# Eight-head mLSTM in a vision tower on Trainium2: the order of steps within a pair on TensorE and VectorE

## The edit

Only calls change places, within a pair. On TensorE `turn_back(p)` moves ahead of `turn(p+2)` and `keys(p+1)`, and `output(p)` ahead of `up(p+2)`. On VectorE `normalise(p)` moves ahead of `forget(p+1)`, `gated(p)` ahead of `decay(p+1)` and `keys(p+1)`, and `add(p)` ahead of `conv(p+2)`. The small pieces (`bits.step`, `rest.gather`, `settle(0)`) keep their place at the end of the pair, so that they now follow the convolution directly.

```diff
@@ -667,13 +667,14 @@
                     attend(p)
                     if more:
                         queries(p + 1)
-                        if p + 2 < NP:
-                            turn(p + 2)
-                        keys(p + 1)
                     turn_back(p)
                     if p + 2 < NP:
+                        turn(p + 2)
+                    if more:
+                        keys(p + 1)
+                    output(p)
+                    if p + 2 < NP:
                         up(p + 2)
-                    output(p)
                     if p == 3:
                         pe.wait_ge(c_k, 2 * p + 4)
                         bits.totals(pe)
@@ -908,18 +909,18 @@
                     if more:
                         values(p + 1)
                     variances(p)
+                    normalise(p)
                     if more:
                         forget(p + 1)
-                    normalise(p)
+                    gated(p)
                     if more:
                         decay(p + 1)
                         keys(p + 1)
-                    gated(p)
-                    if p + 2 < NP:
-                        conv(p + 2)
                     if p == NP - 1:
                         settle(1)
                     add(p)
+                    if p + 2 < NP:
+                        conv(p + 2)
                     if p < 4:
                         bits.step(dve, p)
```

## What the kernel has to compute

```python
# one image: s = 36 tokens, x: (s, 192)
xm, z = split(x @ W_up, 2)                       # two halves of 288
xc = silu(causal_conv4(xm) + conv_b)             # a convolution of 4 taps along the tokens
q, k, v = xc @ Wq, xc @ Wk, xm @ Wv
ig, fg = cat(q, k, v) @ Wi + bi, cat(q, k, v) @ Wf + bf      # eight gates of each kind
F = cumsum(log_sigmoid(fg))                      # along the tokens, for each head
log_D = where(tril, F[:, None] - F[None, :], -inf) + ig[None, :]
m = max(log_D, axis=-1)
C = (q @ k.T / sqrt(36)) * exp(log_D - m)
h = (C / (max(abs(C.sum(-1)), exp(-m)) + 1e-6)) @ v
h = head_layernorm(h) * norm_w
y = (h + skip * xc) * silu(z)
out = layernorm(x + y @ W_down)
```

## Where the time went without the edit

| what | value |
|---|---|
| median of 3 runs | 2581.3 us (2573.34 to 2583.25) |
| the profiled execution | 2577.02 us |
| its span, first to last instruction | 2575.2 us |
| TensorE busy over the span | 2179.4 us (85%) |
| mean granted TensorE clock | 0.881 |
| 11 pairs, start of the first `scores` to start of the last | 94.89 to 396.83 us |

### Profiler output for the unedited kernel

The page is one execution under the profiler, slowest core; times in us unless marked ns, Lnnn a source line. Parts: engine busy times, 40 slices in busy tenths (PEclk is TensorE's granted clock), DMA queues, the critical chain, the costliest instruction groups (busy, mean ns, idle before and its releaser), DMA issues. The chain is left out here.

```text
span 2575.2 us, 46822 instructions
## 1 busy us (share of the span) xinstructions
PE 2179.4 (85%) x17545; PEld 1915.3 (74%) x17545; DVE 1490.0 (58%) x3843; ACT 872.2 (34%) x1874; POOL 905.3 (35%) x834
## 2 busy tenths in 40 slices
PE   7999996679869965997899989998999996663598
PEld 7888884467758864996677668887999996552487
DVE  1667776746667864632899863333444336777434
ACT  0333434722234422333555531111111113676211
POOL 0223224710020043554656630230233331473546
PEclk9989896789979956998999999998999998755599
DMA  9900000081000043552000005012666652000354
GB/s 257 204 1 1 1 1 20 1 187 43 2 1 2 2 168 119 184 187 81 16 11 11 1 1 214 26 41 78 230 210 213 214 194 59 6 1 1 114 173 124
DMA packets 117734, 218.79 MB, mean 85 GB/s; under 512 B 14028, under 2 KB 89753, under 8 KB 110725
## 3 DMA queue, kind: packets, MB, share of 16 engines
q1 hardware_dynamic: 106596, 195.13, 24.6%
q0 software_dynamic: 10912, 20.67, 2.5%
HBM read 164.63 MB, written 51.11 MB: 84 GB/s over the span
## 5 line engine op out<-in xcount | busy, mean ns | idle before, releaser
L2615 POOL COPY bl_swiglu_w<-ahead_w2swiglu_w 128x1152 f32 x51 | 58.2, 1144 | 272.3 <-PE psum L2675 213.4
L2717 ACT ACTIVATE bl_swiglu_sg<-psum 128x384 f32<-128x384 f32 x102 | 50.1, 491 | 303.3 <-PE psum L2664 303.3
L2653 PE MATMUL psum<-bl_swiglu_xt,bl_swiglu_w 128*128 128x128 f32 x1224 | 147.4, 278 | 2.2 <-DVE bl_swiglu_hid L2770 1.6
L2653 PEld LDWEIGHTS psum<-bl_swiglu_xt,bl_swiglu_w 128*128 128x128 f32 x1224 | 145.5, 194 | 2.8 <-issue 2.8
L2744 DVE COPY bl_swiglu_xt<-psum 128x256 f32<-128x256 f32 x51 | 21.6, 424 | 198.0 <-PE psum L2634 198.0
L2131 POOL DMA_INDIRECT rows_in<-tower_h,tower_spots x66 | 65.2, 988 | 173.4 <-DVE tower_spots L3068 140.0
L2729 ACT ACTIVATE bl_gelu_hid<-psum,bl_gelu_w 128x128 f32<-128x128 f32 x258 | 71.3, 377 | 111.0 <-POOL bl_gelu_w L2615 108.2
L2675 PE MATMUL psum<-bl_swiglu_w,bl_swiglu_hid 128*128 128x192 f32 x612 | 107.9, 326 | 0.0
L2675 PEld LDWEIGHTS psum<-bl_swiglu_w,bl_swiglu_hid 128*128 128x128 f32 x612 | 98.3, 190 | 0.1
L2930 PE MATMUL psum<-tower_xT,shared_w 128*128 128x256 f32 x432 | 96.4, 379 | 0.6 <-ACT tower_xT L2994 0.6
L3000 ACT ACTIVATE shared_sg<-psum 128x512 f32<-128x512 f32 x54 | 32.2, 597 | 187.8 <-PE psum L2937 187.8
(11 more groups left out here) (682 smaller groups left out, 6109.0 us busy)
## 6 DMA issues: line engine op xcount, KB each, us to landing
bl_swiglu_w<-in_swiglu_w SPq DMA_DIRECT2D x51, 1152.0 KB, 5.1
bl_gelu_w<-in_gelu_w SPq DMA_DIRECT2D x43, 576.0 KB, 4.3
bl_relu_w<-in_relu_w SPq DMA_DIRECT2D x25, 576.0 KB, 4.0
rows_in<-tower_zeros SPq DMA_DIRECT2D x1, 14065.0 KB, 61.4
rows_in<-tower_zeros SPq DMA_DIRECT2D x1, 13968.0 KB, 59.8
ahead_w2swiglu_w<-in_swiglu_w SPq DMA_DIRECT2D x1, 9216.0 KB
tok_x<-in_x SPq DMA_DIRECT2D x11, 648.0 KB, 12.5
ahead_w2gelu_w<-in_gelu_w SPq DMA_DIRECT2D x1, 5400.0 KB
```

Source lines behind the costliest of these rows:

```text
L2615: pool.tensor_copy(w2[:, n % DEEP], w2all[:, e, :].rearrange("p e n -> p (e n)")).then_inc(s_w2, 1)
L2653: pe.matmul(up_tile(n, j, i, side), w[:, o:o + 128], xt[:, n % 2, side, :], start=(i == 0), stop=False, skip_group_check=True)
L2717: act.activation(sg[:, j], bank_pair(n, j)[:, 0, 0:3 * BLOCK].rearrange("p (i n) -> p i n", i=3), ACT.Silu).then_inc(s_silu, 1)
```

## Measured

Faster: a run takes 0.73% less time than it did.

| | median | runs | ratio to before, 95% interval |
|---|---|---|---|
| before | 2578.15 us | 4, 2573.34 to 2583.25 | |
| after | 2557.20 us | 4, 2556.24 to 2560.83 | 0.9927, 0.9911 to 0.9943 |

The change is 21 us faster, 0.7%. The interval of the table tells how well these four agree with each other, not how far another four would lie from them.

A forecast was written before the change was run, and what follows sets the result against it. The bound was a loop per pair: TensorE from scores through attend, then VectorE to the sum, 28.35 us. Direct -1.4 us and short stretches -6.4 us made -7.8, from 2581.3 to 2573.5 us; range 2563 to 2586.

The forecast's parts named there:

- The sum ahead of the convolution, and what is late next: At `scores`: VectorE's sum is never last; TensorE waits for ScalarE's thresholds instead, 0.8 us in every pair.
- The bound: Whole pair: TensorE from `scores` through `attend`, then VectorE to the sum, 28.35 us; TensorE waits only at `scores`.
- The heads turned back early: At `turn_back`: new TensorE wait of 0.8 to 0.9 us where queries run at full clock; clean pair gains 0.2 us.
- Gates, decay, POOL's peaks: Behind normalisation: later work costs nothing; POOL's peaks end 2.3 us ahead of `scores`; pair 9 waits for them, gain 0.
- The convolution last: At pair end: the convolution ends 1.78 us behind the start of `scores` and hides completely.
- The scales in pair 3: At `scores(4)`: scales come 2.3 us late behind the convolution; the step takes 30.45 us, a loss of 1.1.
- The short stretches: At `scores`: half-clock stretches behind waits of 1.56 us or more; four of five go, 1.6 us each, -6.4 us.
- the term for the long stretches: Behind `attend`: half-clock stretches, mostly 6.7 us long, stay as they are; 0, with -5 to +5 us open.
- The clock falls as often as before: Rival, short stretches: split waits still pull the clock down, leaving only the direct -1.4 us, 2579.9 us; chance 0.25.
- Long stretches go too: Rival, behind `attend`: two of five long stretches go as well, 2568.5 us, or three, 2566; chance 0.17.
- New falls: Rival, at `turn_back`: the new wait brings half clock in the keys, 3.3 us a pair, 2590 to 2597 us; chance 0.08.
- It doesn't do what it says: Rival, at `attend`: a convolution over 5 us behind `scores` delays the weighing, +9 us, 2589 us; chance 0.04.

The follow-up runs named there:

- before_again: The kernel before, unchanged, run and profiled a second time: 2570.8 us.
- after_again: The changed kernel, unchanged, run and profiled a second time: 2568.8 us.
- after_repeat: The changed kernel, unchanged, run once more with more rounds: 2565.4 us, ratio 0.9941 to before.
- before_mixed: The kernel before with values(p+1) and attend(p) issued on TensorE by tiles in turn: 2561.5 us, ratio 0.9938 to before.
- calm_wait_half: after_mixed with settle(0) spread over pairs 6 to 9 and one useless ScalarE copy ahead of the thresholds' exponential: 2557.0 us against before's 2572.2.
- after_mixed: The changed kernel with values(p+1) and attend(p) issued on TensorE by tiles in turn: 2561.8 us, ratio 0.9929 to before.
- the three calm kernels: after_mixed with settle(0) spread, plus one ScalarE copy, two copies, or forget back ahead of normalise: 2557.0, 2570.6 and 2556.5 us.
- best2: best with settle(0) spread over four pairs and gated ahead of decay in pair 9 too: 2546.6 us, ratio 0.9900 to before.
- best: after_mixed with turn ahead of turn_back, thresholds ahead of up-projection, pair 3's scales and small pieces moved, pair 9's decay ahead of gated: 2555.3 us, ratio 0.9917 to before.
- heads_only: The changed kernel without its last exchange: up stays ahead of output, the convolution ahead of the sum: 2586.5 us, ratio 1.0050 to before.
- calm_wait_one: As calm_wait_half, but with two useless ScalarE copies ahead of the thresholds' exponential: 2570.6 us against before's 2572.2.

## Review

### Why the prediction was right or wrong

*The sum ahead of the convolution, and what is late next.* Right: `scores` waits for the thresholds in every pair but 4 and 10, 0.90 us where I took 0.8.

*The bound.* The loop was read rightly, but two places were missed. Pair 9 of before waits 2.31 us at `output` and only 0.47 at `scores(10)`, and behind that wait the clock falls: an eleventh stretch. "Nowhere else in a pair does TensorE wait" isn't so there.

*The heads turned back early.* Right: 0.88 us for 0.8 to 0.9, in just those pairs whose queries run at full clock. With the 0.1 us at `scores` a clean pair gained 0.03 us instead of 0.2 (28.35 to 28.32).

*Gates, decay, POOL's peaks.* Right: POOL's L493 is never last but ahead of `scores(10)`, as said for pair 9. In pair 0 it ends 3.1 us ahead of `scores`, not 2.3, since it took 4.2 us and not 4.83. Pair 9, though, was put at no gain. It went from 26.15 us (before_again, no stretch at its `scores`) to 25.27: the change takes away the wait at `output(9)` and its stretch. The prediction had no wait of 1.56 us or more but pair 4's, and overlooked `scores(10)`, which waits 2.60 us; in after_again and after_repeat a short stretch comes with it.

*The convolution last.* Right: it ends 1.7 us behind `scores` in pair 0, for 1.8, and holds up nothing.

*The scales in pair 3.* Right: 30.46 us for 30.45, and the clock falls behind that wait of 2.49 us. *`settle(0)`*: 0.18 us of waiting for 0.4.

*The short stretches.* Right in mechanism and size. Of five to seven one is left, in all three profiles of after, and each costs 1.6 to 1.7 us. What the removed waits are worth can be estimated with the `attend` stretches out of the way: before_mixed takes 291.3 us, and the changed kernel without them and with pair 7 calm would take 287.5 - 8 x 0.41 = 284.2 us (calm_wait_half less its copies), which is 7.1 us less. That is five short stretches and 0.3 us in pair 9, less the 1.15 of pair 3. No run is exactly that kernel. The forecast of 7.8 us had four short stretches in it and 1.4 us of direct gain, most of it from pairs with a long stretch, so the two numbers are near each other but not the same sum.

*The step that failed* is the term for the long stretches: "For the long ones I see no reason to change", put at 0 with -5 to +5 us left open. It wasn't their price. The working had a pair with a long stretch at 30.6 us, and it took 30.60 in after_again. It was how many strike. In the recorded comparison five (four long) became three short ones, and the stage gained 15.7 us where the sum had 7.8: 7.9 us too little, of which the seven pairs with such a stretch in either kernel make up about 7.4 and pair 9 most of the rest. Over all profiles these stretches cost about 11 us in both of before (302 - 291) and 2, 11 and 5 us in after (286.2, 295.2 and 289.0 against 284.2). A part of that is the lower price, 2.3 us for a long one instead of 2.7 and 0.6 for a short one instead of 1.3 (31.22 - 28.35 - 1.6), which for the strikes of before is 2 to 3 us and was in the sum. The rest is fewer or shorter strikes. Whether fewer are to be expected of the changed kernel in the long run (3, 7 and 2 against 5 and 5), three profiles can't tell; that stays open.

Luck was underestimated beside it: one execution differs from the next by up to 9 us in this stage and by up to 7 behind it, and my lower bound of 2563 allowed for 5. The four runs behind the recorded median were at the good end (2556 to 2561, where later runs went to 2569). A further 3 us of the distance to the forecast are in the kernel before, whose median was 2581.3 over the three runs that I had and 2578.2 over four. Of the 12 us between the medians of all runs, by these estimates, 7 are from the waits and some 5 from the `attend` stretches.

*The rivals.* "The clock falls as often as before": refuted for the stretches behind waits. The waits were split, and two waits of 0.9 us in a pair brought none; the rule that I cited from the Trainium skill ("TensorE: Matmul & The Clock Gate", "A second HAM failure mode: psum-queue depth-cycling"), by which frequent small idling makes the clock swing, doesn't hold here for waits of 0.9 or even 1.3 us. "Long stretches go too" was the rival nearest to the recorded result (2566 to 2568.5), and had 0.17; it described the first profile of after (three short ones), not the second (seven, four of them long). "New falls": none. "It doesn't do what it says": no.

### What to carry to other kernels

When a trace shows stretches at half clock, note for each what TensorE did just before it begins, and sort them: those behind a wait can be had by making the wait shorter, even if the idle time is only split in two, and those behind a run of narrow matmuls by dealing that run out among wide ones. That cost a clean pair nothing here (28.34 us for 28.35), but it starts the run earlier, and in pair 7 of after_mixed its input wasn't ready yet. Steps exchanged on two engines may have to be exchanged as a whole; here each half alone only moved the wait to a worse place. And where such stretches strike by luck, four runs can agree to 5 us and still be 5 us off the kernel's median: take runs on several occasions, and more than one profile, before a gain of half a per cent is believed or its cause named.

### What the runs showed of the hardware that I had not expected

TensorE's clock fell to 1.2 GHz with no wait at all, behind 3.1 us of matmuls with 37 columns each, in 22 of 50 pairs of the five profiles of before and after; with the same matmuls in two pieces of 1.6 us and 96 x 288 ones between them it never did (before_mixed, the three calm kernels and best2: 0 of 50; best had none there either, and the one of after_mixed came with a wait inside `attend`). Which of the 50 pairs are struck, no run here explains. Behind a wait at `scores` it fell after all 12 of 1.56 us or more in the two profiles of before, 6 of 9 of 1.79 to 2.42 us in before_mixed, 8 of 9 of 2.32 to 2.85 us in heads_only, 7 of 8 of about 1.72 us in calm_wait_one, and none of 8 of 1.31 to 1.34 us in calm_wait_half. So the length isn't all of it: a wait of 2.33 us passed without a fall. And a stretch can last: where TensorE waited 1.6 us inside the narrow matmuls, the clock stayed down for 13.4 us of uninterrupted work.
